# Copying the turned row maxima out of PSUM on VectorE instead of ScalarE, in a macaron block with softmax attention

## The chip, the core and the metric

The kernel runs on one core of a Trainium2 chip. The metric is the device time of one execution in microseconds (us), the median of several. An attention stage of 128 units of work takes most of it, between two feed-forward stages.

## The reference, cut to what matters

```python
def attn(x, Q, K, VO):                     # x: (8, 512, 128) after layernorm, 16 heads of rank 64
    xq = einsum('btd,hrd->bthr', x, Q)
    xk = einsum('bud,hrd->buhr', x, K)
    scores = einsum('bthr,buhr->bthu', xq, xk) / sqrt(dim)
    attn = softmax(scores, axis=3)
    return einsum('bthu,bud,hde->bte', attn, x, VO)

x = x + 0.5 * ffn(layernorm(x))            # three blocks of two quantised linears with lora
x = x + attn(layernorm(x), Q, K, VO)
x = x + 0.5 * ffn(layernorm(x))
```

The softmax needs the maximum of each row of scores. The kernel finds it with a coarse product of the queries and keys in one half precision part each, and later subtracts it inside the exact product, as two more rows of the contraction.

## The kernel before

There are 8 batches of 512 tokens and 16 heads, so 128 heads of work (NH = 128), numbered k in one sequence. Each engine runs a function `slot` once for each k, in an order written out by hand. Slots -5 to 3 and 120 to 128 are written out one by one, and the rest is a loop whose round is four slots (j = 0 to 3). Heads are projected two at a time, as a pair.

What a slot holds, on the engines that matter here:

- TensorE, `slot`: the exact scores of head k+1 in two halves, a = 0 and 1 (`scores`, lines 931 and 932, eight matmuls); in even slots the turning of the row maxima of the next pair (`turn_max`, line 924, four matmuls of 128 columns, increments `m_turned`); the outputs of head k-1 (`outputs`, lines 953 to 955, twelve matmuls of 129 or 128 columns, increments `o_done`); the first half of the weighted sum over tokens of head k (`weigh`, lines 942 to 944); the coarse scores for head k+4 (`maxima`, line 918, four matmuls, increments `max_mm` after each two); in odd slots two projections (`project`, lines 910 to 912); the second half of the weighted sum.
- VectorE, `slot`: the reciprocals and the addition of the outputs of head k-1 to x (`add_out`, lines 737 and 740); two maximum reductions over the coarse scores (`reduce_max`, line 727, increments `max_red`); in odd slots the low parts of the new queries and keys (lines 716 and 721); the low part of the weighted sum (`y_low`, line 732, increments `yl_ready`).
- ScalarE, `slot`: two exponentials (`exps`, line 467), the two halves of the probabilities in half precision (`p_high`, line 472), in even slots the copy of the turned maxima between those two (`row_max`, line 463), in odd slots the high parts of queries and keys (lines 454 and 458), and the high part of the weighted sum (`y_high`, line 477).
- GpSimd: the low part of the probabilities (`p_low`, line 330).

The coarse scores and the exact scores share the PSUM banks `s_ps[0]` and `s_ps[1]`. So half a of the exact scores waits until reduction a of the slot before has read its bank (`max_red`), and the coarse product waits until the exponentials have read theirs.

The turned maxima lie in `qj_ps[64:128]`, one bank of PSUM, and go to rows 64 to 127 of two places of the ring `head_ops` (the view `q2`), in one instruction that reads its source twice: 64 partitions by 1024 elements. It increments `m_ready`, on which TensorE waits before the scores that use that pair (a slot later) and before it projects into `qj_ps` again. `mcol`, the untransposed maxima, is double buffered by pair. VectorE, before it writes a buffer again in an even slot, waits for `m_turned`, which says that TensorE has read it.

Of the kernel before, what the change touches and what calls it, by code (L numbers as in the profile page):

```python
# [17 lines left out]
ACT = mybir.ActivationFunctionType  # L18
# [4 lines left out]
def macaron(nc, x_d, q_d, k_d, vo_d, qw_d, sc_d, bias_d, la_d, lb_d, gam_d, bet_d, out_d):  # L23
    B, T, D = x_d.shape
# [10 lines left out]
    NH = B * H  # L35
# [9 lines left out]
    with ctx:  # L45
# [3 lines left out]
        def sem(name):  # L49
            return ctx.enter_context(nc.semaphore(name))  # L50
# [57 lines left out]
        q2 = head_ops[:, :, 1, :]  # L108
# [18 lines left out]
        qj_ps = ps[:, 5, :]  # L127
# [48 lines left out]
        m_turned = sem("m_turned")  # L176
        m_ready = sem("m_ready")
# [176 lines left out]
        def _(act):  # L354
# [65 lines left out]
            def halves_turned(b, src):  # L420
                act.wait_ge(xn_t, b + 1)
                nc.scalar.activation(xt_hi[:, b, :], src, ACT.Copy).then_inc(xth_ready, 1)
# [29 lines left out]
            def q_high(pair, buf):  # L452
                act.wait_ge(q_proj, pair + 1)
                nc.scalar.activation(pair_ops[:, buf, 0, :], qj_ps, ACT.Copy).then_inc(qh_ready, 1)

            def k_high(pair, buf):
                act.wait_ge(k_proj, pair + 1)
                nc.scalar.activation(pair_ops[:, buf, 2, :], kj_ps, ACT.Copy).then_inc(kh_ready, 1)

            def row_max(pair, ring):  # L460
                act.wait_ge(m_turned, pair + 1)
                rows = qj_ps[64:128, :].rearrange("p (a t) -> p a t", a=1).to_broadcast([64, 2, T])
                nc.scalar.activation(q2[64:128, ring:ring + 2, :], rows, ACT.Copy).then_inc(m_ready, 1)

            def exps(k, par, a):
                act.wait_ge(s_done, 2 * k + (a + 1))
                nc.scalar.activation(p32[:, par, 2 * a:2 * a + 2, :], s_ps[a], ACT.Exp,  # L467
                                     scale=exp_scale[:, 0:1]).then_inc(exp_done, 1)

            def p_high(k, par, a):  # L470
                act.wait_ge(exp_done, 2 * k + (a + 1))
                nc.scalar.activation(p_hi[:, par, 2 * a:2 * a + 2, :], p32[:, par, 2 * a:2 * a + 2, :],  # L472
                                     ACT.Copy).then_inc(phi_done, 1)

            def y_high(k):
                act.wait_ge(av_half, 2 * k + 2)
                nc.scalar.activation(y_hi[:, :], y_ps, ACT.Copy).then_inc(yh_ready, 1)  # L477

            def pair_free(pair, buf, uses):

                act.wait_ge(spread_done[buf][0], 80 * uses)
                act.wait_ge(spread_done[buf][1], 80 * uses)
                act.wait_ge(max_mm, 4 * (pair - 1))

            def slot(k, j, lo, hi):

                if lo >= -1 and hi + 1 < NH:
                    for a in range(2):
                        if lo + 1 >= 2:
                            act.wait_ge(plo_done, 2 * (k - 1) + (a + 1))  # L490
                        exps(k + 1, (j + 1) % 2, a)
                    if lo + 1 >= 2:
                        act.wait_ge(av_half, 2 * (k - 1) + 1)
                    p_high(k + 1, (j + 1) % 2, 0)
                if j % 2 == 0 and lo >= -2 and hi + 2 < NH:
                    row_max(2 * (k // 4 if quad[0] is None else quad[0]) + (j // 2 + 1), (j + 2) % 4)
                if lo >= -1 and hi + 1 < NH:
                    if lo + 1 >= 2:
                        act.wait_ge(av_half, 2 * (k - 1) + 2)
                    p_high(k + 1, (j + 1) % 2, 1)  # L500
                if j % 2 == 1 and hi + 5 < NH:
                    turn = k // 4 if quad[0] is None else quad[0]
                    pair = 2 * turn + ((j + 5) // 2)
                    if lo + 5 >= 4:
                        pair_free(pair, ((j + 5) // 2) % 2, turn + (j + 5) // 4)
                    q_high(pair, ((j + 5) // 2) % 2)
                    k_high(pair, ((j + 5) // 2) % 2)
                if 0 <= lo < SG:
                    halves_turned(SG + k, late_ps)
                if lo >= 0:  # L510
                    if lo >= 1:
                        act.wait_ge(o_done, k)
                    y_high(k)

            quad = [None]

            for k in range(-5, 4):
                slot(k, k % 4, k, k)

                if k == 0:  # L520
                    halves_tokens(3, SG)
                    norm_apply(3, 1, [2])
                if k == 1:
                    halves_tokens(3, SG + 1)
                    norm_apply(3, 1, [3])
                if k == 2:
                    halves_tokens(3, SG + 2)
                    halves_tokens(3, SG + 3)
            with act.Fori(1, NH // 4 - 2) as i:
                quad[0] = i  # L530
                for j in range(4):
                    slot(4 * i + j, j, 4 + j, NH - 12 + j)
            quad[0] = None
            for k in range(NH - 8, NH):
                slot(k, k % 4, k, k)
                if k == NH - 2:
                    norm_apply(4, 0)
# [5 lines left out]
        def _(dve):  # L543
# [126 lines left out]
            def split(b, src):  # L670
                dve.wait_ge(xth_ready, b + 1)
                nc.vector.tensor_tensor(xt_lo[:, b, :], src, xt_hi[:, b, :], ALU.subtract).then_inc(xsplit_done, 1)  # L672
# [41 lines left out]
            def q_low(pair, buf):  # L714
                dve.wait_ge(qh_ready, pair + 1)
                nc.vector.tensor_tensor(pair_ops[:, buf, 1, :], qj_ps, pair_ops[:, buf, 0, :],
                                        ALU.subtract).then_inc(ql_ready, 1)

            def k_low(pair, buf):
                dve.wait_ge(kh_ready, pair + 1)  # L720
                nc.vector.tensor_tensor(pair_ops[:, buf, 3, :], kj_ps, pair_ops[:, buf, 2, :],
                                        ALU.subtract).then_inc(kl_ready, 1)

            def reduce_max(unit, par, t):

                dve.wait_ge(max_mm, unit + 1)
                nc.vector.tensor_reduce(mcol[:, par, t, M_ROWS], s_ps[t % 2], AX.X, ALU.max,  # L727
                                        negate=True).then_inc(max_red, 1)

            def y_low(k):  # L730
                dve.wait_ge(yh_ready, k + 1)
                nc.vector.tensor_tensor(y_lo[:, :], y_ps, y_hi[:, :], ALU.subtract).then_inc(yl_ready, 1)  # L732

            def add_out(mine, k, batch):

                dve.wait_ge(o_done, k + 1)
                mine(dve, nc.vector.reciprocal(rinv[:, :].rearrange("p (a b) -> p a b", a=2), o_ps[:, :, :, D]))  # L737
                for t in range(TT):
                    row = x[:, bass.ds(batch * TT + t, 1), :].rearrange("p a d -> p (a d)")
                    ins = nc.vector.scalar_tensor_tensor(row, o_ps[:, t // 2, t % 2, 0:D], rinv[:, t:t + 1], row,  # L740
                                                         ALU.mult, ALU.add)
                ins.then_inc(o_added, 1)

            def slot(mine, i, k, j, lo, hi):
                if lo >= 1 and lo - 1 < NH:
                    if lo >= 2:
                        dve.wait_ge(o_added, k - 1)
                    add_out(mine, k - 1, (i * 4 + (j - 1)) // H)
                if lo >= -4 and hi + 4 < NH:
                    if j % 2 == 0 and lo >= 0:  # L750
                        dve.wait_ge(m_turned, 2 * i + (j // 2 + 1))
                    for a in range(2):
                        reduce_max(2 * k + (8 + a), (j // 2) % 2, 2 * (j % 2) + a)
                pair = 2 * i + (j + 5) // 2
                buf = ((j + 5) // 2) % 2
                if j % 2 == 1 and hi + 5 < NH:
                    if lo + 5 >= 4:
                        dve.wait_ge(spread_done[buf][0], 80 * (i + (j + 5) // 4))
                        dve.wait_ge(spread_done[buf][1], 80 * (i + (j + 5) // 4))
                    q_low(pair, buf)  # L760
                    k_low(pair, buf)
                if 0 <= lo < SG:
                    split(SG + k, late_ps)
                if 0 <= lo and hi < NH:
                    y_low(k)
# [306 lines left out]
```

## Time and profile before

| | |
|---|---|
| median of 3 runs | 1090.06 us (1088.86 to 1090.77) |
| the profiled execution, its own time | 1090.24 us |
| its span in the trace | 1088.4 us |
| TensorE busy | 1032.6 us, 95% |
| ScalarE busy | 878.2 us, 81% |
| VectorE busy | 810.1 us, 74% |
| GpSimd busy | 572.1 us, 53% |

In the rows, times are in microseconds from the start of the span unless marked ns. PE is TensorE's matmuls, PEld its weight loads, DVE is VectorE, ACT ScalarE and POOL GpSimd. A row of the timeline merges like instructions that follow each other: start, time to the end of the last, engine, line, operation, what is written and what is read, and the count. What stands in brackets is the idle time of the engine before, and what ended it. The ends of matmuls are modelled, so one row can reach into the next; the start of the next matmul tells more. A pair of slots, even and odd, takes 13.07 us.

### The profile page before, as it was taken

How to read it: one execution, taken by the hardware profiler on the slowest of the kernel's cores; microseconds unless marked ns; L12 is line 12 of the kernel's file. 1: busy time of each engine (PE TensorE's matmuls, PEld its weight loads, DVE VectorE, ACT ScalarE, POOL GpSimd, SP SyncE). 2: the span in 40 equal slices, each digit the busy share in tenths (PEclk: the TensorE clock that was granted, in tenths of full speed). 3: DMA queues.
4: the chain of work that ended last, by engine and by line, in shares of the span. 5: the costliest groups of instructions: out<-in, count | busy, mean ns of one | idle time of the engine just before them, and what ended most of it. 6: DMA issues, size and time to landing. Idle time of an engine off the chain costs nothing.

```text
span 1088.4 us, 22723 instructions
## 1 busy us (share of the span) xinstructions
PE 1032.6 (95%) x6574; PEld 525.0 (48%) x6574; DVE 810.1 (74%) x1760; ACT 878.2 (81%) x1069; POOL 572.1 (53%) x289
## 2 busy tenths in 40 slices
PE   5899578999999999999999999999999999997997
PEld 3666334444444444444444444444444444445765
DVE  7856976777777777777777777777777777778556
ACT  4775478888888888888888888888888888886553
POOL 3111137666666666666666666666666666661000
PEclk9999879999999999999999999999999999998999
DMA  8000122222222223223222222223323322210002
GB/s 229 2 1 1 32 56 57 61 58 58 58 58 58 58 63 63 62 63 63 62 58 58 58 58 58 58 61 63 63 61 63 63 58 58 58 30 2 1 2 78
DMA packets 71677, 59.07 MB, mean 54 GB/s; under 512 B 11168, under 2 KB 70560, under 8 KB 71648
## 3 DMA queue, kind: packets, MB, share of 16 engines
q1 hardware_dynamic: 71392, 58.31, 24.7%
q10 hardware_dynamic: 256, 0.39, 0.1%
q8 instruction: 16, 0.26, 0.1%
q14 instruction: 13, 0.11, 0.0%
HBM read 6.23 MB, written 2.10 MB: 8 GB/s over the span
## 4 chain that ended last, share of the span: by engine, by line
PE 85%; DVE 9%; ACT 3%; issue 1%; DMA 1%; SPq 0%; DVEq 0%; ACTq 0%
PE ps L931 11%; PE ps L942 10%; PE ps L932 10%; PE ps L944 10%; PE ps L943 10%; PE ps L918 6%; PE ps L840 3%; PE ps L910 3%; PE ps L954 3%; PE ps L861 3%; PE ps L953 3%; PE ps L955 3%; PE ps L832 3%; PE ps L911 2%; PE ps L912 2%; PE ps L854 2%
## 5 line engine op out<-in xcount | busy, mean ns | idle before, releaser
L330 POOL TENSOR_TENSOR p_lo<-work_b,p_hi 128x1024 f16<-128x1024 f32 x256 | 541.8, 2128 | 310.2 <-ACT p_hi L472 308.5
L727 DVE TENSOR_REDUCE mcol<-ps 128x2 f16<-128x1024 f32 x256 | 302.5, 1226 | 7.4 <-PE ps L918 4.6
L467 ACT ACTIVATE work_b<-ps,exp_scale 128x1024 f32<-128x1024 f32 x256 | 272.2, 1112 | 23.7 <-PE ps L932 17.6
L472 ACT ACTIVATE p_hi<-work_b 128x1024 f16<-128x1024 f32 x256 | 262.5, 1051 | 1.6
L931 PE MATMUL ps<-head_ops 128*128 128x512 f16 x512 | 196.1, 383 | 2.7 <-DVE xt_lo L672 1.6
L932 PE MATMUL ps<-head_ops 128*128 128x512 f16 x512 | 195.3, 381 | 0.0
L942 PE MATMUL ps<-p_hi,xn_hi 128*128 128x512 f16 x512 | 195.2, 381 | 0.0
L943 PE MATMUL ps<-p_hi,xn_lo 128*128 128x512 f16 x512 | 194.3, 380 | 0.0
L944 PE MATMUL ps<-p_lo,xn_hi 128*128 128x512 f16 x512 | 194.3, 379 | 0.0
L740 DVE SCALAR_TENSOR_TENSOR x<-ps,rinv,x 128x128 f32 (+1 forms) x512 | 144.2, 344 | 26.1 <-DVE rinv L737 25.7
L737 DVE RECIPROCAL rinv<-ps 128x4 f32<-128x4 f32 x128 | 23.4, 183 | 160.7 <-PE ps L955 160.6
L477 ACT ACTIVATE y_hi<-ps 128x512 f16<-128x512 f32 x128 | 76.4, 597 | 52.2 <-PE ps L944 50.7
L953 PE MATMUL ps<-vo_hi,y_hi 128*128 (+1 forms) x512 | 97.9, 222 | 8.2 <-DVE y_lo L732 8.2
L931 PEld LDWEIGHTS ps<-head_ops 128*128 128x128 f16 x512 | 50.1, 98 | 92.8 <-DVE mcol L727 41.2
L732 DVE TENSOR_TENSOR y_lo<-ps,y_hi 128x512 f16<-128x512 f32 x128 | 88.5, 691 | 8.2 <-ACT y_hi L477 2.6
L954 PE MATMUL ps<-vo_lo,y_hi 128*128 (+1 forms) x512 | 94.4, 222 | 0.0
L955 PE MATMUL ps<-vo_hi,y_lo 128*128 (+1 forms) x512 | 93.9, 221 | 0.0
L918 PE MATMUL ps<-pair_ops 64*128 64x512 f16 x512 | 79.1, 385 | 4.5 <-DVE mcol L727 1.9
L942 PEld LDWEIGHTS ps<-p_hi,xn_hi 128*128 (+1 forms) x512 | 50.1, 98 | 63.7 <-issue 26.1
L944 PEld LDWEIGHTS ps<-p_lo,xn_hi 128*128 (+1 forms) x512 | 50.2, 98 | 60.8 <-issue 0.6
L932 PEld LDWEIGHTS ps<-head_ops 128*128 128x128 f16 x512 | 50.4, 98 | 48.2 <-issue 1.4
L395 ACT ACTIVATE work_a<-work_b,bet,gam 128x512 f32<-128x512 f32 x48 | 35.3, 818 | 44.8 <-DVE work_b L650 44.8
(106 smaller groups left out, 1425.8 us busy)
## 6 DMA issues: line engine op xcount, KB each, us to landing
head_ops<-pair_ops SPq DMA_DIRECT2D x512, 64.0 KB, 2.0
head_ops<-pair_ops SPq DMA_DIRECT2D x128, 128.0 KB, 2.4
x<-x_dram SPq DMA_DIRECT2D x8, 256.0 KB, 5.9
out<-x SPq DMA_DIRECT2D x8, 256.0 KB, 3.2
vo_last<-wvo_dram SPq DMA_DIRECT2D x1, 1024.0 KB, 12.9
qk<-wq_dram SPq DMA_DIRECT2D x1, 512.0 KB, 5.3
qk<-wk_dram SPq DMA_DIRECT2D x1, 512.0 KB, 6.1
scl<-scales_dram ACTq DMA_DIRECT2D x8, 48.0 KB, 5.2
```

Source lines behind the costliest of these rows:

```text
L330: pool.tensor_tensor(p_lo[:, par, rows, :], p32[:, par, rows, :], p_hi[:, par, rows, :], ALU.subtract).then_inc(plo_done, 1)
L467: nc.scalar.activation(p32[:, par, 2 * a:2 * a + 2, :], s_ps[a], ACT.Exp, scale=exp_scale[:, 0:1]).then_inc(exp_done, 1)
L472: nc.scalar.activation(p_hi[:, par, 2 * a:2 * a + 2, :], p32[:, par, 2 * a:2 * a + 2, :], ACT.Copy).then_inc(phi_done, 1)
L727: nc.vector.tensor_reduce(mcol[:, par, t, M_ROWS], s_ps[t % 2], AX.X, ALU.max, negate=True).then_inc(max_red, 1)
L740: ins = nc.vector.scalar_tensor_tensor(row, o_ps[:, t // 2, t % 2, 0:D], rinv[:, t:t + 1], row, ALU.mult, ALU.add)
L918: ins = nc.tensor.matmul(s_ps[t % 2][:, e, :], pair_ops[half, buf, 0, t * 128:(t + 1) * 128], pair_ops[half, buf, 2, :], start=True, stop= ...
L931: nc.tensor.matmul(s_ps[a][:, u % 2, :], k1[:, ring, keys], q1[:, ring, :], start=True, stop=False)
L932: ins = nc.tensor.matmul(s_ps[a][:, u % 2, :], k2[:, ring, keys], q2[:, ring, :], start=False, stop=True)
L942: nc.tensor.matmul(y_ps, xh, p_hi[:, par, u, :], start=(u == 0), stop=False)
L943: nc.tensor.matmul(y_ps, xl, p_hi[:, par, u, :], start=False, stop=False)
L944: ins = nc.tensor.matmul(y_ps, xh, p_lo[:, par, u, :], start=False, stop=(u == TT - 1))
L953: nc.tensor.matmul(o, y_hi[:, cols], vh, start=True, stop=False)
```

## The change

`row_max` goes from ScalarE to VectorE. On ScalarE the two `p_high` of an even slot now follow each other. On VectorE the copy becomes the first thing in an even slot, before `add_out`, with its wait on `m_turned`; the older wait on `m_turned` before the reductions is dropped, since the new one comes earlier in the same queue. It is there in all 64 even slots from -2 to 124. TensorE's order and waits stay as they are, and no buffer or transfer changes.

```diff
@@ scalar
-            def row_max(pair, ring):
-                act.wait_ge(m_turned, pair + 1)
-                rows = qj_ps[64:128, :].rearrange("p (a t) -> p a t", a=1).to_broadcast([64, 2, T])
-                nc.scalar.activation(q2[64:128, ring:ring + 2, :], rows, ACT.Copy).then_inc(m_ready, 1)
@@ scalar, slot
                     p_high(k + 1, (j + 1) % 2, 0)
-                if j % 2 == 0 and lo >= -2 and hi + 2 < NH:
-                    row_max(2 * (k // 4 if quad[0] is None else quad[0]) + (j // 2 + 1), (j + 2) % 4)
-                if lo >= -1 and hi + 1 < NH:
                     if lo + 1 >= 2:
                         act.wait_ge(av_half, 2 * (k - 1) + 2)
                     p_high(k + 1, (j + 1) % 2, 1)
@@ vector
+            def row_max(pair, ring):
+                dve.wait_ge(m_turned, pair + 1)
+                rows = qj_ps[64:128, :].rearrange("p (a t) -> p a t", a=1).to_broadcast([64, 2, T])
+                nc.vector.tensor_copy(q2[64:128, ring:ring + 2, :], rows).then_inc(m_ready, 1)
@@ vector, slot
+                if j % 2 == 0 and lo >= -2 and hi + 2 < NH:
+                    row_max(2 * i + (j // 2 + 1), (j + 2) % 4)
                 if lo >= 1 and lo - 1 < NH:
                     if lo >= 2:
                         dve.wait_ge(o_added, k - 1)
                     add_out(mine, k - 1, (i * 4 + (j - 1)) // H)
                 if lo >= -4 and hi + 4 < NH:
-                    if j % 2 == 0 and lo >= 0:
-                        dve.wait_ge(m_turned, 2 * i + (j // 2 + 1))
                     for a in range(2):
                         reduce_max(2 * k + (8 + a), (j // 2) % 2, 2 * (j % 2) + a)
```

VectorE in slot 122, an even one behind the loop (the loop has the same order, with register instructions in between), first the low part of the slot before, then the even slot. Before:

```order
L732 TENSOR_TENSOR y_lo<-ps,y_hi 128x512 [waits yh_ready]
L737 RECIPROCAL rinv<-ps 128x4 [waits o_done,o_added]
L740 SCALAR_TENSOR_TENSOR x<-ps,rinv,x 128x128 [waits vch]
L740 SCALAR_TENSOR_TENSOR x<-ps,rinv,x 128x128 x3
L727 TENSOR_REDUCE mcol<-ps 128x2 [waits max_mm,m_turned]
L727 TENSOR_REDUCE mcol<-ps 128x2 [waits max_mm]
L732 TENSOR_TENSOR y_lo<-ps,y_hi 128x512 [waits yh_ready]
```

After:

```order
L729 TENSOR_TENSOR y_lo<-ps,y_hi 128x512 [waits yh_ready]
L725 CAST head_ops<-ps 64x2x512 [waits m_turned]
L734 RECIPROCAL rinv<-ps 128x4 [waits o_done,o_added]
L737 SCALAR_TENSOR_TENSOR x<-ps,rinv,x 128x128 [waits vch]
L737 SCALAR_TENSOR_TENSOR x<-ps,rinv,x 128x128 x3
L719 TENSOR_REDUCE mcol<-ps 128x2 [waits max_mm] x2
L729 TENSOR_TENSOR y_lo<-ps,y_hi 128x512 [waits yh_ready]
```

The copy (CAST) now stands between the low part of the weighted sum and the reciprocal, and all that follows in the even slot stands behind it.

ScalarE in slot 120, the first even one behind the loop. Before:

```order
L467 ACTIVATE work_b<-ps,exp_scale 128x1024 [waits s_done,plo_done] x2
L472 ACTIVATE p_hi<-work_b 128x1024 [waits exp_done,av_half]
L463 ACTIVATE head_ops<-ps 64x2x512 [waits m_turned]
L472 ACTIVATE p_hi<-work_b 128x1024 [waits exp_done,av_half]
L477 ACTIVATE y_hi<-ps 128x512 [waits av_half,o_done]
```

After:

```order
L462 ACTIVATE work_b<-ps,exp_scale 128x1024 [waits s_done,plo_done] x2
L467 ACTIVATE p_hi<-work_b 128x1024 [waits exp_done,av_half] x2
L472 ACTIVATE y_hi<-ps 128x512 [waits av_half,o_done]
```

The second half of the probabilities and the high part of the weighted sum now have one instruction less ahead of them.

## Rows read from the trace of the kernel before

**Rows 1.** The page: busy time by engine, and the granted clock in 40 slices.
```profile
PE 1032.6 (95%) x6574; PEld 525.0 (48%) x6574; DVE 810.1 (74%) x1760; ACT 878.2 (81%) x1069; POOL 572.1 (53%) x289
...
PEclk9999879999999999999999999999999999998999
```

**Rows 2.** The page: the chain that ended last, by engine.
```profile
PE 85%; DVE 9%; ACT 3%; issue 1%; DMA 1%; SPq 0%; DVEq 0%; ACTq 0%
```

**Rows 3.** Groups of VectorE and ScalarE by form: busy us, mean ns, idle before.
```profile
L727 DVE TENSOR_REDUCE mcol<-ps 128x2 f16<-128x1024 f32 x256 | 302.5, 1226 | 7.4 <-PE ps L918 4.6
...
L737 DVE RECIPROCAL rinv<-ps 128x4 f32<-128x4 f32 x128 | 23.4, 183 | 160.7 <-PE ps L955 160.6
...
L617 DVE TENSOR_SCALAR wt<-qw 128x768 f32<-128x768 int32 x1 | 0.6, 554 | 0.0
...
L463 ACT ACTIVATE head_ops<-ps 64x1024 f16<-64x1024 f32 x64 | 65.2, 1018 | 7.1 <-PE ps L924 5.6
```

**Rows 4.** Timeline of TensorE in slot 32, the even one at 536 us, and on.
```profile
536.54 0.39 PE L924 MATMUL ps<-ident,mcol 128*128 128x128 f16 x4
536.77 0.22 PE L953 MATMUL ps<-vo_hi,y_hi 128*128 x1
...
537.39 0.22 PE L955 MATMUL ps<-vo_hi,y_lo 128*128 x1
...
538.84 0.60 PE L918 MATMUL ps<-pair_ops 64*128 64x512 f16 x4
...
540.46 0.38 PE L944 MATMUL ps<-p_lo,xn_hi 128*128 128x512 f16 x1
540.68 0.38 PE L931 MATMUL ps<-head_ops 128*128 128x512 f16 x1
...
541.33 0.38 PE L932 MATMUL ps<-head_ops 128*128 128x512 f16 x1
541.69 0.39 PE L931 MATMUL ps<-head_ops 128*128 128x512 f16 x1
```

**Rows 5.** Timeline of VectorE in the same stretch.
```profile
534.38 0.68 DVE L716 TENSOR_TENSOR pair_ops<-ps,pair_ops 128x512 f16<-128x512 f32 x1
534.98 0.68 DVE L721 TENSOR_TENSOR pair_ops<-ps,pair_ops 128x512 f16<-128x512 f32 x1
535.71 0.69 DVE L732 TENSOR_TENSOR y_lo<-ps,y_hi 128x512 f16<-128x512 f32 x1
537.72 0.18 DVE L737 RECIPROCAL rinv<-ps 128x4 f32<-128x4 f32 x1 [1.32 <-PE ps L955]
538.12 1.12 DVE L740 SCALAR_TENSOR_TENSOR x<-ps,rinv,x 128x128 f32 x4 [0.22 <-DVE rinv L737]
539.27 2.36 DVE L727 TENSOR_REDUCE mcol<-ps 128x2 f16<-128x1024 f32 x2
541.72 0.69 DVE L732 TENSOR_TENSOR y_lo<-ps,y_hi 128x512 f16<-128x512 f32 x1
```

**Rows 6.** The even slot before that one: TensorE's turn, VectorE's reciprocal.
```profile
523.47 0.39 PE L924 MATMUL ps<-ident,mcol 128*128 128x128 f16 x4
...
524.74 0.18 DVE L737 RECIPROCAL rinv<-ps 128x4 f32<-128x4 f32 x1 [1.41 <-PE ps L955]
```

**Rows 7.** Timeline, slots -2 and 1: first copy after an idle wait; reductions right behind the additions.
```profile
138.68 0.59 PE L924 MATMUL ps<-ident,mcol 128*128 128x128 f16 x4 [5.58 <-DVE pair_ops L716]
...
139.31 1.02 ACT L463 ACTIVATE head_ops<-ps 64x1024 f16<-64x1024 f32 x1 [5.57 <-PE ps L924]
...
139.85 2.36 DVE L727 TENSOR_REDUCE mcol<-ps 128x2 f16<-128x1024 f32 x2 [0.72 <-PE ps L918]
...
159.98 1.13 DVE L740 SCALAR_TENSOR_TENSOR x<-ps,rinv,x 128x128 f32<-128x128 f32 x4
161.03 1.22 DVE L727 TENSOR_REDUCE mcol<-ps 128x2 f16<-128x1024 f32 x1
```

**Rows 8.** Timeline: coarse products and the first reductions behind them, where VectorE idled before.
```profile
168.67 0.39 PE L918 MATMUL ps<-pair_ops 64*128 64x512 f16 x2
...
169.17 1.23 DVE L727 TENSOR_REDUCE mcol<-ps 128x2 f16<-128x1024 f32 x1 [0.41 <-PE ps L918]
...
944.48 1.23 DVE L727 TENSOR_REDUCE mcol<-ps 128x2 f16<-128x1024 f32 x1 [0.27 <-PE ps L918]
...
949.84 0.61 PE L918 MATMUL ps<-pair_ops 64*128 64x512 f16 x4
...
950.28 1.23 DVE L727 TENSOR_REDUCE mcol<-ps 128x2 f16<-128x1024 f32 x1 [0.21 <-PE ps L918]
...
957.50 1.23 DVE L727 TENSOR_REDUCE mcol<-ps 128x2 f16<-128x1024 f32 x1 [0.28 <-PE ps L918]
```

**Rows 9.** Timeline of ScalarE in slots 32 and 33.
```profile
535.88 2.12 ACT L467 ACTIVATE work_b<-ps,exp_scale 128x1024 f32<-128x1024 f32 x2 [0.21 <-PE ps L932]
537.89 1.06 ACT L472 ACTIVATE p_hi<-work_b 128x1024 f16<-128x1024 f32 x1
538.97 1.02 ACT L463 ACTIVATE head_ops<-ps 64x1024 f16<-64x1024 f32 x1
540.01 1.06 ACT L472 ACTIVATE p_hi<-work_b 128x1024 f16<-128x1024 f32 x1
541.10 0.60 ACT L477 ACTIVATE y_hi<-ps 128x512 f16<-128x512 f32 x1
541.74 2.13 ACT L467 ACTIVATE work_b<-ps,exp_scale 128x1024 f32<-128x1024 f32 x2
```

## The prediction

> **What bounds the kernel now.** I read the page's busy times first, then its chain, then the groups, then the timeline of one pair of slots. TensorE is busy 95% of the span and carries 85% of the chain that ended last [rows 1, 2]. The reader is to see that VectorE still carries 9% of it, although it is busy only 74%. The timeline says where. In the even slot at 536 us TensorE starts the second half of the exact scores at 541.69, 0.36 us after the matmul before it, where its neighbours follow each other in 0.22 (540.46 to 540.68) [rows 4]. It waits there for the second reduction, which ends at 539.27 + 2.36 = 541.63 [rows 5]. So once in a pair of slots TensorE stands some 0.15 us, and whatever delays the reductions of an even slot delays TensorE by the full amount, because nothing stands between these reductions and the next scores. In the odd slot the projections lie between, and there is room.
>
> What starts the reductions? The first starts 0.43 us after the first coarse matmul (538.84 to 539.27) [rows 4, 5]. It does the same, 0.44, at 949.84 to 950.28, where VectorE had stood idle for 0.21 us [rows 8]. So TensorE starts them, and VectorE is ready just before: its additions end at 538.12 + 1.12 = 539.24, 0.03 before. The overlap of neighbours counts too: at 161 us a reduction starts 0.08 before the additions end (159.98 + 1.13 against 161.03) [rows 7]. **The additions therefore have about 0.11 us to spare**, and I use 0.10.
>
> **What the change removes.** One ScalarE instruction of 1.018 us in each even slot, 64 in all, 65.2 us of busy time [rows 3]. I cost this at nothing. Behind it on ScalarE stand the second `p_high`, `y_high` and the exponentials. The exponentials begin at 541.74, with no idle time before them [rows 9]; the scores they read end, by the modelled end of the matmul at 541.33, at 541.71 [rows 4], so an idle ScalarE would gain them some 0.03 us. `y_high` could start a little sooner, but its user `y_low` starts at 541.72 behind the reductions on VectorE [rows 5], so nothing arrives earlier. The copy's user, the scores a slot later, gets the ring earlier than before.
>
> **What it adds.** One VectorE instruction of 64 partitions by 1024 elements from PSUM in each even slot, with a wait on `m_turned`; queued behind it are the reciprocal, the four additions, the two reductions and `y_low`, and behind those TensorE's scores and outputs. VectorE idles 1.32 and 1.41 us before the reciprocal in these slots [rows 5, 6], and a copy of 1.2 us seems to fit. It does not, because the maxima are turned late in that window. The reciprocal starts 0.33 us after the last output matmul starts (537.39 to 537.72) [rows 4, 5]. The turning is four matmuls from 536.54, and the next one starts at 536.77, so its last starts at about 536.71, and the copy could start at 537.04, 0.50 after the turning began. In the other direction, the only copy that ever stood waiting for its turning began 0.63 after it, when the four rows took 0.59 us instead of 0.39 [rows 7]; with the shorter rows that is 0.43, close to my 0.50. The **window** is from 537.04 to 537.72, 0.68 us. In the slot before it is 524.74 - (523.47 + 0.50) = 0.77 us [rows 6]. The two alternate through the stage, so the mean is 0.72, and with the 0.10 of the additions the copy has **0.82 us of cover**.
>
> How long does the copy hold VectorE? No VectorE instruction in the trace copies from PSUM with one source. The nearest rows are the reductions: also one source, also 1024 float32 elements from PSUM, 1.226 us each [rows 3], two in 2.36 [rows 5], so a follower starts 1.13 us after. From below stands ScalarE's own 1.018 us for this copy [rows 3], and far below the SBUF instruction at line 617, 768 elements in 0.554 us [rows 3]. Line 617 has a faster pace than anything from PSUM: line 716 takes 0.68 us for 512 elements [rows 5], more than line 617 for 768. At the pace of line 617, 1024 elements would take 0.554 x 1024 / 768 = 0.74 at most. From above: the reciprocal starts after the copy has fully ended, with a gap as between line 721 and line 732 in the odd slot, 534.98 + 0.68 = 535.66 to 535.71, 0.05 [rows 5]; that is 1.28 us. I take 1.20, between 1.13 and 1.28, since the reduction is the nearest row.
>
> By the Trainium skill, "VectorE: DVE Perf Modes", "Why PSUM operands drop a tier", a float32 operand in PSUM leaves VectorE at one element in a cycle, whereas the same copy between SBUF places could run at two. The row of line 617 agrees for SBUF, the reductions can't decide it for a copy, and the page speaks against this change. Its cost table gives 120 cycles plus one per element from PSUM, which is an estimate of 1.19 us by that page, and the sum would be the same as below.
>
> **The sum.** The copy delays the reciprocal, the additions and (past their 0.10) the reductions, these by 1.20 - 0.82 = 0.38 us, TensorE's second half of the scores by the same, and everything on TensorE behind it, up to the next turning, moves along. The loop is closed through TensorE, so each even slot pays it in full. Even slots with reductions behind them are 2 to 122, 61 of them. The tight ones are 4 to 118, 58 of them: 58 x 0.38 = 22.0 us. In slots 2, 120 and 122 the reductions wait 0.41, 0.27 and 0.28 us for the coarse product behind the additions [rows 8]. Each has the 0.08 of overlap too, so that with the short window of 0.68 these cost 0.03, 0.17 and 0.16, 0.4 us together. Slot -2 starts its reductions at 139.85 [rows 7] and would start them after 139.18 + 1.13 = 140.3, 0.4 later. Slots 0 and 124 I cost at nothing: in slot 124 no reduction stands behind the copy, and the additions are then used a slot later. Sum: 22.0 + 0.4 + 0.4 = **22.8 us**. Against the profiled execution's own time, 1090.24, that is 1113.0; the median of the runs shown is 0.2 less, which I neglect. Forecast 1113.0 us, +2.1%.
>
> **Bounds.** A copy of 1.02 gives 58 x 0.20 = 11.6, about 12 in all, 1102. One of 1.28 gives 58 x 0.46 = 26.7, about 28 in all, 1118. If the 0.10 of spare time in the additions is not there, add 5.8, so 1119 for my value and up to 1124.
>
> **Rivals.**
> 1. *The copy is hidden.* If VectorE copies at the pace of line 617, 0.74 us or less, it fits under 0.82 and no wait remains: 1090. The idle time before the reciprocals, 160.7 us over 128 [rows 3], speaks for it; that the source is PSUM speaks against it, where every row of VectorE is at the slow pace. Chance 0.10.
> 2. *The reciprocal is held until the copy has ended.* The copy works on partitions 64 to 127, all its neighbours start at partition 0. Then the footprint is the 1.226 us of a reduction and a gap of 0.05, 1.28, with the term 58 x 0.46: 1118. Nothing in the trace changes partitions in this way, so nothing speaks for or against. Chance 0.15. The Trainium skill, "VectorE: DVE Perf Modes", "Two Vector instructions with no wait between them", says that an instruction whose operand starts in another group of 32 partitions than that of the last instruction with an operand in the same memory starts only when the earlier ones have finished; no row here shows such a pair.
> 3. *ScalarE was late.* With the copy hidden, ScalarE's relief decides: `y_high` starts at 541.10 right behind `p_high` [rows 9], and the weighted sum that it reads ends by the modelled end at 540.46 + 0.38 = 540.84 [rows 4]. So it is at most 0.26 us late. If TensorE's pace followed this by 0.1 us in each even slot, 61 x 0.10 = 6 us would be won: 1084. It needs the copy to last under 0.82 us and the reductions not to be last, and they are last in every tight slot. Chance 0.02.
> 4. *It costs more than the delay.* The longer stands of TensorE could bring the granted clock down, as in the slices that show 8 or 7 [rows 1], or the additions have nothing to spare: 1119 to 1130. Chance 0.08.
> 5. The rest, 0.65, is the forecast's own case, 1108 to 1117.
>
> **Numbers.** From 1102 to 1120 lie the forecast's case and rival 2, together 0.80. No change can be told from the old time within 0.2%, 2.2 us, which is about what a measurement of this kernel resolves. Slower by more: 0.65 + 0.15 + 0.08 = 0.88. Same: 0.10. Faster: 0.02.
>
> **What would show it.** In the profile after, an even slot's copy starts 0.50 us after the turning begins and lasts about 1.2 us; the reciprocal follows it without idle time and starts 1.6 to 1.8 us after the turning instead of 1.17 and 1.27; the first reduction comes 0.8 us after the coarse matmul instead of 0.43 and is no longer released by it; TensorE's wait before the second half of the scores grows from 0.15 to about 0.5 us; the pair of slots takes 13.45 us instead of 13.07; and odd slots do not change. ScalarE's idle time grows by 65 us and more. The forecast is wrong if the copy takes 0.7 us, if the turning is announced earlier than I take it to be, or if the reductions keep their 0.43.

## The result and the profile after

| | before | after |
|---|---|---|
| median | 1089.46 us (4 runs) | 1105.04 us (4 runs, 1104.16 to 1105.80) |
| span of the profiled execution | 1088.4 us | 1103.1 us |
| a pair of slots, turning to turning | 13.07 us | 13.35 us |

The changed kernel takes 1.014 times the time of before (95% interval 1.0127 to 1.0152), 15.6 us more by the medians. The forecast was 1113.0 us with a range of 1102 to 1120. The sign and the place of the loss were right; the size came out too large, by 7 us of the 22.8 by the medians and by 8 by the spans.

The page of the changed kernel, busy time by engine and the chain that ended last, to hold against [rows 1, 2]:

```profile
PE 1040.7 (94%) x6574; PEld 523.9 (47%) x6574; DVE 877.9 (80%) x1824; ACT 811.6 (74%) x1005; POOL 569.5 (52%) x289
...
PE 62%; DVE 27%; issue 6%; ACT 3%; DVEq 2%; DMA 1%; SPq 0%; ACTq 0%
```

VectorE's share of the chain goes from 9% to 27%, while its busy share goes only from 74% to 80%. ScalarE lost 67 us of work and the kernel did not get faster.

An even slot of the changed kernel, to hold against [rows 5]: timeline of VectorE, with the turning on TensorE at 555.86. By the count of the turnings, of which there is one in each even slot from -2 on, this is slot 60, and the rows before at 536 us are of slot 58, not 32; nothing hangs on the number, since the slots of the loop are alike but for the two that alternate.

```profile
555.02 0.69 DVE L729 TENSOR_TENSOR y_lo<-ps,y_hi 128x512 f16<-128x512 f32 x1
556.28 1.23 DVE L725 CAST head_ops<-ps 64x1024 f16<-64x1024 f32 x1 [0.57 <-PE ps L921]
557.54 0.18 DVE L734 RECIPROCAL rinv<-ps 128x4 f32<-128x4 f32 x1
557.95 1.13 DVE L737 SCALAR_TENSOR_TENSOR x<-ps,rinv,x 128x128 f32 x4 [0.22 <-DVE rinv L734]
558.99 2.35 DVE L719 TENSOR_REDUCE mcol<-ps 128x2 f16<-128x1024 f32 x2
561.25 0.68 DVE L729 TENSOR_TENSOR y_lo<-ps,y_hi 128x512 f16<-128x512 f32 x1
```

The copy starts 0.42 us after the turning, for which VectorE has idled 0.57 us, and then takes 1.23. The reciprocal follows without idle time, 1.68 us after the turning began instead of 1.17 and 1.27. The first reduction comes at 3.13 instead of 2.73 and 2.82.

Timeline of TensorE in slot 60, to hold against [rows 4]:

```profile
555.86 0.39 PE L921 MATMUL ps<-ident,mcol 128*128 128x128 f16 x4
...
558.24 0.61 PE L915 MATMUL ps<-pair_ops 64*128 64x512 f16 x4
...
559.87 0.38 PE L941 MATMUL ps<-p_lo,xn_hi 128*128 128x512 f16 x1
560.27 0.39 PE L928 MATMUL ps<-head_ops 128*128 128x512 f16 x1
...
560.92 0.38 PE L929 MATMUL ps<-head_ops 128*128 128x512 f16 x1
561.40 0.39 PE L928 MATMUL ps<-head_ops 128*128 128x512 f16 x1
...
562.06 0.38 PE L929 MATMUL ps<-head_ops 128*128 128x512 f16 x1
562.27 0.22 PE L950 MATMUL ps<-vo_hi,y_hi 128*128 x1
562.33 0.22 PE L951 MATMUL ps<-vo_lo,y_hi 128*128 x1
```

TensorE now stands before both halves of the scores: 0.40 us from matmul to matmul before the first and 0.48 before the second, where 0.22 is the pace and 0.22 and 0.36 stood before [rows 4]. The second half starts 5.54 us after the turning, before it was 5.15 and 5.24. That is 0.35 us more in the mean, but the pair of slots grew by only 0.28. The granted clock was full (1.00) from 184 to 940 us in both kernels, so it has no part in this, and the clock of my rival 4 is out. Something behind the scores gave 0.07 back. It is found in the outputs. In the kernel before, they start like this (timeline of TensorE behind [rows 4]):

```profile
542.35 0.38 PE L932 MATMUL ps<-head_ops 128*128 128x512 f16 x1
542.60 0.23 PE L953 MATMUL ps<-vo_hi,y_hi 128*128 x1
542.73 0.23 PE L954 MATMUL ps<-vo_lo,y_hi 128*128 x1
```

From the last score matmul to the second output matmul it is 0.38 us here and 0.27 after (562.06 to 562.33). In the alternate slots the difference is smaller, 0.03. The mean is the missing 0.07.

The profiled time then adds up. From slot 4 to slot 120 there are 58 pairs with 0.28 us each, 16.2. Up to the turnings of slots 122 and 124 0.14 each is added, 0.3. The turning of slot 4 comes 1.57 us earlier than before (182.11 against 183.68), which is a gain. The rest up to the end of the span is 0.2 less. The sum is 16.2 + 0.3 - 1.6 - 0.2 = 14.7, the difference of the spans.

### The profile page after: what moved, and what is told of

It is laid out like the page before. It is cut to its first block, busy times and chain, and to the rows that moved or that the text cites. A ratio compares the mean times of both kernels' runs of the same rounds, so it can differ in the third digit from the quotient of the medians.

```text
span 1103.1 us, 22661 instructions
## 1 busy us (share of the span) xinstructions
PE 1040.7 (94%) x6574; PEld 523.9 (47%) x6574; DVE 877.9 (80%) x1824; ACT 811.6 (74%) x1005; POOL 569.5 (52%) x289
## 4 chain that ended last, share of the span: by engine, by line
PE 62%; DVE 27%; issue 6%; ACT 3%; DVEq 2%; DMA 1%; SPq 0%; ACTq 0%
DVE mcol L719 13%; PE ps L928 9%; PE ps L929 8%; PE ps L939 5%; PE ps L941 5%; PE ps L940 5%; DVE x L737 3%; PE ps L915 3%; PE ps L837 3%; PE ps L907 3%; PE ps L858 3%; PE ps L829 3%; PE ps L909 2%; PE ps L908 2%; PE ps L951 2%
## 5 line engine op out<-in xcount | busy, mean ns | idle before, releaser
L462 ACT ACTIVATE work_b<-ps,exp_scale 128x1024 f32<-128x1024 f32 x256 | 277.6, 1111 | 53.5 <-PE ps L929 51.9
L467 ACT ACTIVATE p_hi<-work_b 128x1024 f16<-128x1024 f32 x256 | 255.5, 1050 | 0.0
L725 DVE CAST head_ops<-ps 64x1024 f16<-64x1024 f32 x64 | 78.6, 1228 | 36.8 <-PE ps L921 36.7
L950 PE MATMUL ps<-vo_hi,y_hi 128*128 (+1 forms) x512 | 95.4, 221 | 6.4 <-DVE y_lo L729 6.4
```

## The experiments

The theory after the result: the copy costs what it overruns its window by, and nothing else; ScalarE's relief is a gain of its own. The rival is that added work on VectorE costs by its amount, wherever it stands.

**The copy in two pieces on VectorE.** Against the changed kernel:

```diff
-            def row_max(pair, ring):
-                dve.wait_ge(m_turned, pair + 1)
-                rows = qj_ps[64:128, :].rearrange("p (a t) -> p a t", a=1).to_broadcast([64, 2, T])
-                nc.vector.tensor_copy(q2[64:128, ring:ring + 2, :], rows).then_inc(m_ready, 1)
+            def row_max(pair, ring, e):
+                if e == 0:
+                    dve.wait_ge(m_turned, pair + 1)
+                nc.vector.tensor_copy(q2[64:128, ring + e, :], qj_ps[64:128, :]).then_inc(m_ready, 1)
...
                 if 0 <= lo and hi < NH:
                     y_low(k)
+                if j % 2 == 0 and lo >= -2 and hi + 2 < NH:
+                    row_max(2 * i + (j // 2 + 1), (j + 2) % 4, 1)
```

TensorE's waits on `m_ready` count heads instead of pairs.

> The copy stays on VectorE but is cut in two of 64 partitions by 512 elements, one for each head of the pair: the first stays at the head of the even slot, the second stands behind the low part of the weighted sum in the same slot, where VectorE waits 1.2 us for the outputs of the odd slot. Same computation, same busy time on VectorE but for one fixed cost. Theory (only the place counts: the copy starts 0.42 us after the turning, and has until 1.17 plus 0.10 us; ScalarE's relief is a gain of its own): the first half takes 0.69 us and ends at 1.11, the second is hidden too, the pair of slots takes 13.00 us (13.07 before, 13.35 after the change), the written-out first slots gain 1.5 us, the whole 1083 to 1086 us. Rival (VectorE's added work or the switch of partitions costs wherever it stands): 13.2 us or more, 1098 to 1106.

Measured: 1085.97 us against 1089.8, ratio 0.9965 (0.9953 to 0.9978), 13.01 us a pair. It is faster than both kernels, although VectorE is busier than in the changed one, 893.7 us against 877.9. VectorE in an even slot of this kernel, slot 62, with the turning at 559.33:

```profile
559.75 0.69 DVE L725 CAST head_ops<-ps 64x512 f16<-64x512 f32 x1 [0.57 <-PE ps L923]
560.50 0.18 DVE L734 RECIPROCAL rinv<-ps 128x4 f32<-128x4 f32 x1
560.90 1.13 DVE L737 SCALAR_TENSOR_TENSOR x<-ps,rinv,x 128x128 f32 x4 [0.22 <-DVE rinv L734]
562.05 2.36 DVE L719 TENSOR_REDUCE mcol<-ps 128x2 f16<-128x1024 f32 x2
564.36 0.69 DVE L729 TENSOR_TENSOR y_lo<-ps,y_hi 128x512 f16<-128x512 f32 x1
565.08 0.69 DVE L725 CAST head_ops<-ps 64x512 f16<-64x512 f32 x1
566.29 0.18 DVE L734 RECIPROCAL rinv<-ps 128x4 f32<-128x4 f32 x1 [0.52 <-PE ps L954]
```

The reciprocal starts 0.75 us after the first piece, which is 1.17 us after the turning, as in the kernel before, and behind the second piece there are still 0.52 us of waiting. The place decides, not the load; the rival falls.

**ScalarE's relief alone.** The kernel before, with ScalarE's copy of 16 elements:

```diff
-                rows = qj_ps[64:128, :].rearrange("p (a t) -> p a t", a=1).to_broadcast([64, 2, T])
-                nc.scalar.activation(q2[64:128, ring:ring + 2, :], rows, ACT.Copy).then_inc(m_ready, 1)
+                rows = qj_ps[64:128, 0:8].rearrange("p (a t) -> p a t", a=1).to_broadcast([64, 2, 8])
+                nc.scalar.activation(q2[64:128, ring:ring + 2, 0:8], rows, ACT.Copy).then_inc(m_ready, 1)
```

> The kernel before with ScalarE's copy shortened to 16 elements of the 1024, so the ring keeps old values for the rest and the output is not the reference's. It shows ScalarE's relief alone. Theory (the relief is worth 0.07 us in a pair of slots, through the high part of the weighted sum, and 1.5 us in the first slots; the short copy still takes 0.2 us): 13.00 to 13.02 us, 1084 to 1086 us. Rival (as I had forecast, the relief is worth nothing): 13.07 us and 1090 us.

Measured: 1084.46 us, ratio 0.9951 (0.9938 to 0.9963), 13.00 us a pair. So the relief that I had costed at nothing is worth 5.3 us where VectorE gets no copy, of which 58 x 0.07 = 4.1 are in the pairs of slots. `y_low` of the even slot, in the kernel before at 541.72 behind reductions that end at 541.63 [rows 5], starts without the gap here (timeline of VectorE):

```profile
535.22 2.36 DVE L727 TENSOR_REDUCE mcol<-ps 128x2 f16<-128x1024 f32 x2
537.52 0.69 DVE L732 TENSOR_TENSOR y_lo<-ps,y_hi 128x512 f16<-128x512 f32 x1
```

It starts 0.06 before the reductions end (537.58). In the kernel before, `y_high` ended at 541.70 [rows 9] and held it back.

**The copy on the lower partitions.** Against the changed kernel, with `spare` a buffer of its own:

```diff
-                rows = qj_ps[64:128, :].rearrange("p (a t) -> p a t", a=1).to_broadcast([64, 2, T])
-                nc.vector.tensor_copy(q2[64:128, ring:ring + 2, :], rows).then_inc(m_ready, 1)
+                rows = qj_ps[0:64, :].rearrange("p (a t) -> p a t", a=1).to_broadcast([64, 2, T])
+                nc.vector.tensor_copy(spare[0:64, :, :], rows).then_inc(m_ready, 1)
```

> The changed kernel, but VectorE's copy reads partitions 0 to 63 of the same bank and writes partitions 0 to 63 of a spare buffer, as long as before. The ring is not filled, so the output is not the reference's. Theory (the reciprocal is held until the copy has ended because the copy starts at another partition than its neighbours): the reciprocal starts 1.13 us after the copy instead of 1.26, the pair takes 13.22 us instead of 13.35, the whole 1097 us. Rival (the gap comes from the wait for the outputs or is that of any copy): 1.26 us, 13.35 us, 1105 us as in the changed kernel.

Measured: 1097.44 us, ratio 1.008 (1.0063 to 1.0096), 13.21 us a pair.

```profile
537.97 1.22 DVE L726 CAST spare<-ps 64x1024 f16<-64x1024 f32 x1 [0.57 <-PE ps L922]
539.11 0.17 DVE L735 RECIPROCAL rinv<-ps 128x4 f32<-128x4 f32 x1
```

The reciprocal starts 1.14 us after the copy began, 0.08 before its end; in the changed kernel it was 1.26 (556.28 to 557.54), 0.03 behind its end. So 0.12 of the 0.14 us a pair come from this follower, and rival 2 of the prediction is what happens; the other 0.02, between the reciprocal and the first reduction, stays open. The copy also writes to another buffer here, but a change of buffer alone costs no overlap: in [rows 7] the reduction at 161.03 writes another buffer than the additions before it and starts 0.08 before their end. The rule of the Trainium skill, "VectorE: DVE Perf Modes", "Two Vector instructions with no wait between them", is that an instruction is held until all earlier ones have finished, if its operand starts in another group of 32 partitions than the last one in the same memory. This pair of runs agrees with it, although here the reciprocal also has a wait of its own, one that was already met.

**The first slots.** The copy on VectorE in slots -2, 0 and 2, on ScalarE behind them:

```diff
@@ scalar, slot
-                if j % 2 == 0 and lo >= -2 and hi + 2 < NH:
+                if j % 2 == 0 and lo >= 4 and hi + 2 < NH:
                     row_max(2 * (k // 4 if quad[0] is None else quad[0]) + (j // 2 + 1), (j + 2) % 4)
@@ vector, slot
+                if j % 2 == 0 and -2 <= lo < 4:
+                    row_max(2 * i + (j // 2 + 1), (j + 2) % 4)
...
-                    if j % 2 == 0 and lo >= 0:
+                    if j % 2 == 0 and lo >= 4:
                         dve.wait_ge(m_turned, 2 * i + (j // 2 + 1))
```

VectorE has the changed kernel's `row_max`.

> The copy on VectorE in slots -2, 0 and 2 alone, on ScalarE in all later ones. Same computation. Theory (in these slots ScalarE has more to do, splitting the second half of the tokens, and is last): the turning of slot 4 starts 1.5 us earlier than before and all pairs of slots take 13.07 us: 1088.5 us. Rival (the gain in the first slots in the changed kernel was the clock or chance): 1090 us, with the turning of slot 4 at 183.7 us as before.

Measured: 1089.39 us against 1089.8, ratio 0.9994 (0.9985 to 1.0002). By the time this is inconclusive, since 1.5 us are 0.14%, inside the interval. The trace is clearer for slots 2 and 3: from turning to turning they take 16.01 us here and 16.02 in the changed kernel, 17.44 before. The slots ahead of them can't be compared in this way, because the granted clock between 136 and 150 us was 0.52 of full speed before and 0.50 in the changed kernel, the lower of its two levels (1.2 GHz) for nearly all of it, and 0.67 here. What ScalarE held up in slots 2 and 3 shows in the kernel before, where the split of tokens at line 422 stands behind the copy and VectorE waits 1.61 us for it (timelines of ScalarE and VectorE):

```profile
170.39 1.02 ACT L463 ACTIVATE head_ops<-ps 64x1024 f16<-64x1024 f32 x1
171.43 1.06 ACT L472 ACTIVATE p_hi<-work_b 128x1024 f16<-128x1024 f32 x1
172.51 0.60 ACT L422 ACTIVATE xt_hi<-ps 128x512 f16<-128x512 f32 x1
...
173.14 0.69 DVE L672 TENSOR_TENSOR xt_lo<-ps,xt_hi 128x512 f16<-128x512 f32 x1 [1.61 <-ACT xt_hi L422]
```

In the changed kernel this wait is 0.27 us (timeline of VectorE):

```profile
171.68 0.69 DVE L664 TENSOR_TENSOR xt_lo<-ps,xt_hi 128x512 f16<-128x512 f32 x1 [0.27 <-ACT xt_hi L422]
```

**ScalarE loaded again.** Which of two things gave the 0.07 us back in the changed kernel? Against it:

```diff
+            def row_max(pair, ring):
+                act.wait_ge(m_turned, pair + 1)
+                nc.scalar.activation(spare[64:128, :, :], vo32[64:128, 0:8, :].rearrange("p (a t) d -> p a (t d)", a=2), ACT.Copy)
...
                     p_high(k + 1, (j + 1) % 2, 0)
+                if j % 2 == 0 and lo >= -2 and hi + 2 < NH:
+                    row_max(2 * (k // 4 if quad[0] is None else quad[0]) + (j // 2 + 1), (j + 2) % 4)
+                if lo >= -1 and hi + 1 < NH:
```

> The changed kernel, with ScalarE as busy as before: in its old place in each even slot ScalarE copies 64 partitions by 1024 elements from one SBUF buffer to a spare one, behind the same wait. Same result. It asks what gave 0.07 us back in each pair of slots. Theory A (the reductions now end so late, 5.41 us after the turning, that the high part of the weighted sum, ready at 5.16, is on time even with ScalarE loaded): 13.35 us as in the changed kernel, and only the first slots lose their 1.5 us, 1106 to 1107 us. Theory B (ScalarE's relief gave the 0.07 back): 13.42 us, 1109 to 1111 us.

Measured: 1105.35 us, ratio 1.0149 (1.0134 to 1.0165), 13.35 us a pair. In the pairs this is theory A. The slots 2 and 3 take 17.09 us, so 1.1 of the 1.4 us come back there; with ScalarE's copy of 16 elements (0.18 us) they take 16.60. The rest of that step no run explains. ScalarE and VectorE in this kernel:

```profile
559.99 0.58 ACT L477 ACTIVATE y_hi<-ps 128x512 f16<-128x512 f32 x1
...
560.92 0.68 DVE L737 TENSOR_TENSOR y_lo<-ps,y_hi 128x512 f16<-128x512 f32 x1
```

`y_high` ends at 560.57, 0.35 us before `y_low` wants it. In the mean of the pairs it ends 5.04 us after the turning, against 5.15 in the kernel before and 5.01 in the changed one, so it is hardly late even with ScalarE loaded; at 5.15 it would still be ahead of the 5.39 at which `y_low` starts. So in the changed kernel the 0.07 is no gain of the relief: the reductions became so late that they cover the lateness of `y_high`. The relief gives its 0.07 only where the reductions are not put off by a copy, as in the runs at 13.00 and 13.01.

**A shorter copy.** Against the changed kernel:

```diff
-                rows = qj_ps[64:128, :].rearrange("p (a t) -> p a t", a=1).to_broadcast([64, 2, T])
-                nc.vector.tensor_copy(q2[64:128, ring:ring + 2, :], rows).then_inc(m_ready, 1)
+                rows = qj_ps[64:128, 0:384].rearrange("p (a t) -> p a t", a=1).to_broadcast([64, 2, 384])
+                nc.vector.tensor_copy(q2[64:128, ring:ring + 2, 0:384], rows).then_inc(m_ready, 1)
```

> The changed kernel with VectorE's copy cut from 1024 to 768 elements, so a quarter of the ring's rows keeps old values and the output is not the reference's. Theory (the cost is what the copy overruns its window by): the copy starts 0.42 us after the turning, takes 0.95, the reciprocal starts at 1.40 and the reductions at 2.85 instead of 3.13: the pair takes 13.07 to 13.08 us instead of 13.35, the whole 1088 to 1090 us. Rival (the cost goes with the work that is added to VectorE): three quarters of 0.35 us stay, 13.26 us, 1100 us.

Measured: 1089.46 us against 1090.18, ratio 0.9992 (0.9982 to 1.0001), 13.08 us a pair.

```profile
535.44 0.96 DVE L725 CAST head_ops<-ps 64x768 f16<-64x768 f32 x1 [0.57 <-PE ps L921]
536.43 0.18 DVE L734 RECIPROCAL rinv<-ps 128x4 f32<-128x4 f32 x1
536.84 1.13 DVE L737 SCALAR_TENSOR_TENSOR x<-ps,rinv,x 128x128 f32 x4 [0.22 <-DVE rinv L734]
537.88 2.35 DVE L719 TENSOR_REDUCE mcol<-ps 128x2 f16<-128x1024 f32 x2
```

A quarter less copy takes 0.27 us from the pair, nearly all of the loss. The reductions still start 0.09 us later than in the kernel before, and the pair is longer by 0.01 only, since the 0.07 of `y_high` is gone here too.

**The copy behind the additions.** In VectorE's slot of the changed kernel the call moves down:

```diff
-                if j % 2 == 0 and lo >= -2 and hi + 2 < NH:
-                    row_max(2 * i + (j // 2 + 1), (j + 2) % 4)
                 if lo >= 1 and lo - 1 < NH:
                     if lo >= 2:
                         dve.wait_ge(o_added, k - 1)
                     add_out(mine, k - 1, (i * 4 + (j - 1)) // H)
+                if j % 2 == 0 and lo >= -2 and hi + 2 < NH:
+                    row_max(2 * i + (j // 2 + 1), (j + 2) % 4)
```

> The changed kernel with the copy behind the additions of the even slot instead of ahead of them. Same computation and the same instructions. Theory (ahead of the reciprocal the copy uses 0.75 us of a wait; behind the additions it uses 0.1): the reductions start 3.95 us after the turning instead of 3.13, the pair takes 14.17 us, the whole about 1154 us. Rival (the place within the slot does not matter, VectorE's load does): 13.35 us, 1105 us.

Measured: 1161.19 us (2 runs), ratio 1.0655 (1.0636 to 1.0674), 14.27 us a pair, 0.1 more than I expected.

```profile
567.45 0.18 DVE L734 RECIPROCAL rinv<-ps 128x4 f32<-128x4 f32 x1 [1.32 <-PE ps L952]
567.85 1.13 DVE L737 SCALAR_TENSOR_TENSOR x<-ps,rinv,x 128x128 f32 x4 [0.22 <-DVE rinv L734]
569.01 1.23 DVE L725 CAST head_ops<-ps 64x1024 f16<-64x1024 f32 x1
570.27 2.36 DVE L719 TENSOR_REDUCE mcol<-ps 128x2 f16<-128x1024 f32 x2
```

Here the additions lose the overlap with their follower as well: the copy starts 0.03 behind their end (568.98) and not 0.08 before it. With the same instructions and the same load, the place is worth 56 us.

**The copy shared out.** Against the kernel before:

```diff
-                rows = qj_ps[64:128, :].rearrange("p (a t) -> p a t", a=1).to_broadcast([64, 2, T])
-                nc.scalar.activation(q2[64:128, ring:ring + 2, :], rows, ACT.Copy).then_inc(m_ready, 1)
+                nc.scalar.activation(q2[64:128, ring, :], qj_ps[64:128, :], ACT.Copy).then_inc(m_ready, 1)
@@ vector
+            def row_max(pair, ring):
+                dve.wait_ge(m_ready, 2 * pair + 1)
+                nc.vector.tensor_copy(q2[64:128, ring + 1, :], qj_ps[64:128, :]).then_inc(m_ready, 1)
...
                     y_low(k)
+                if j % 2 == 0 and lo >= -2 and hi + 2 < NH:
+                    row_max(2 * i + (j // 2 + 1), (j + 2) % 4)
```

TensorE's waits on `m_ready` count heads here as well.

> The copy shared out: ScalarE copies the first head's 512 elements in its old place (0.60 us instead of 1.02), VectorE the second head's 512 behind the low part of the weighted sum. Same computation. Theory (ScalarE's high part of the weighted sum was at most 0.15 us late, so 0.42 us less are enough, and VectorE's half is hidden): the pair takes 13.00 us, the same as with ScalarE freed altogether, the whole 1084 to 1087 us. Rival (the gain goes with what ScalarE is relieved of): 13.04 us, 1087 to 1089 us.

Measured: 1085.13 us, ratio 0.9955 (0.9942 to 0.9969), 13.01 us a pair, so 0.42 us less of ScalarE's copy gives the same as all of it. Of the kernels that copy everything it is the fastest by its median, but its interval overlaps that of the copy in two pieces on VectorE.

**The pair against the start of the reductions.** For each kernel, the start of the first reduction after the turning and the length of the pair, both as means over the 58 pairs from slot 4 to slot 120:

| kernel | reductions at | pair | difference |
|---|---|---|---|
| before | 2.77 | 13.07 | 10.30 |
| changed | 3.13 | 13.35 | 10.22 |
| changed, ScalarE loaded | 3.13 | 13.35 | 10.22 |
| lower partitions | 2.99 | 13.21 | 10.22 |
| shorter copy | 2.86 | 13.08 | 10.22 |
| behind the additions | 4.04 | 14.27 | 10.23 |
| ScalarE's copy short | 2.77 | 13.00 | 10.23 |
| copy in two pieces | 2.78 | 13.01 | 10.23 |
| copy shared out | 2.78 | 13.01 | 10.23 |

From the start of the reductions to the end of the pair it is always 10.22 or 10.23 us, in five kernels in which VectorE's copy sets that start, between 2.86 and 4.04, and in the three in which it is hidden or absent and ScalarE is relieved. Only the kernel before has 0.07 more, the lateness of `y_high`.

## Why the prediction was right, and where its size was off

- **What bounds the kernel: right.** The reductions of an even slot set the start of TensorE's second half of the scores, and any delay of them passes in full (table above), once the 0.07 us of `y_high` are covered (see below). But I had the whole of TensorE's wait before the second half of the scores, growing to 0.5 us. The first reduction is late as well, and holds the first half: of the wait 0.18 us lie before the first half (0.40 for 0.22) and 0.26 before the second (0.48 for 0.22). The sum of the delay is not touched by this.
- **Idle VectorE time is not cover: right.** The reader of 1.32 and 1.41 us of idle time would have called the copy hidden. It can start only 0.57 us into VectorE's idle time.
- **The start of the window: mis-sized.** I took 0.50 us from the turning, measured 0.42. The row of slot -2, corrected for its longer matmuls, gave 0.43, and I preferred the value carried over from another matmul. This made the cost too large by 0.08 us a pair. An earlier turning was one of my own signs of a wrong forecast.
- **The pace: right.** 1.228 us for 1024 elements from PSUM, as the reductions' 1.226. Rival 1, the copy at the pace of line 617, is out.
- **The footprint: mis-sized.** I took 1.20 us, measured 1.26; the hold behind another partition, my rival 2, is real and worth 0.12 against a copy at partition 0. I gave it 0.15. With it the term came out too small by 0.06.
- **The spare time of the additions: right.** From the reciprocal to the first reduction it was 1.55 us, and is now 1.45: the 0.10 was there. With these three, 0.42 + 1.26 + 1.45 = 3.13, which is the measured start of the reductions, 0.36 later in the mean, where I had 0.38. That the two came so close is in part luck, since the errors of 0.08 and 0.06 have opposite signs.
- **"TensorE's second half of the scores by the same, and everything on TensorE behind it, up to the next turning, moves along": the step that failed.** The outputs behind the scores, which are in the odd slot, had a wait of their own for `y_low`, which `y_high` had held back by up to 0.1 us. I had read `y_low` at 541.72 as "behind the reductions", but a follower without a wait would have started about 0.08 before 541.63. Later reductions swallow this wait, so the pair pays 0.28 and not 0.35. Over 58 pairs this is 4.1 us.
- **"I cost this at nothing", ScalarE's relief: wrong.** In slots 2 and 3 the changed kernel wins 1.4 us by the trace, 1.1 of which ScalarE's load takes away again; ScalarE has the second half of the tokens to split there and is late. Where the copy is hidden it gives 0.07 us a pair as well. My rival 3 named this mechanism and priced it at 0.10; it exists, but shows only where the reductions are not delayed.

By the terms: 22.0 us forecast for the 58 pairs, 16.2 measured; 0.8 for the edges, -1.5 measured in the profiled execution (the first slots there depend on the granted clock too). Within the edges, slot -2 was costed at 0.4 us (140.31 - 139.85 is 0.46), and its reductions start 0.70 later, at 140.55; slots 120 and 122 at 0.17 and 0.16, and each took 0.14.

The range held, but the case that I gave 0.65, 1108 to 1117, did not: 1105.0 lies below it. The lower bound of 1102 stood for a copy of 1.02 us. The copy took 1.23 and its follower came after 1.26, so the result is inside the range for another reason than the one the bound was drawn for.

## What to carry to other kernels

Before work is moved into an engine's wait, measure the wait from the moment at which the moved work can start, not from the moment at which the engine goes idle; here 1.3 to 1.4 us of idle time held 0.75 to 0.85 us of room, and a piece that fits (512 elements, 0.69 us) was free while the whole (1.23 us) cost 1.4%. It can pay to cut such work into pieces and give each to a different wait: the copy in two waits of VectorE beats the kernel before by 0.35% and the changed one by 1.7%. And when two engines feed the same consumer, the relief of one shows only once the other is no longer last.

## What was not expected of the hardware

- An instruction of VectorE on partitions 64 to 127 between neighbours at partition 0 costs 0.12 us more than one at partition 0: its follower starts 1.26 instead of 1.14 us after it. The copies themselves take 1.228 and 1.216 us in the mean, so it shows mostly in the follower.
- VectorE's copy from PSUM took 0.69, 0.96 and 1.23 us for 512, 768 and 1024 float32 elements, 0.27 us for each 256.
- The granted clock from 136 to 150 us, at the start of the attention stage, was 0.50 to 0.55 in six of the ten profiled executions and 0.64 to 0.67 in the other four, each of a different kernel. The turning of slot 4 came at 182.11 us in the changed kernel at 0.50 and at 180.39 in the one with the copy on VectorE in the first slots alone, at 0.67, so differences of the first slots between single executions have to be read together with it.
